# Attention stage without loops, a searched order, and the exponentials' scale in a register

### What does this kernel compute?

```python
x = x + 0.5 * ffn(layernorm(x))
x = x + attn(layernorm(x))     # 16 heads of 16, causal
x = x + 0.5 * ffn(layernorm(x))
# attn
scores = einsum('bhqd,bhkd->bhqk', q, k) / sqrt(16)
scores = where(causal, -1e9, scores)
ctx = einsum('bhqk,bhkd->bhqd', softmax(scores), v)
```

### What was edited?

The bodies and their loops are gone: every engine has one straight program over 16 pairs x 20 steps. The points of units and turns are one table, `ITEM_POINTS`, with two places at each tile (before and after the products). `PV_POINTS` is another list, `LEAD` is 24 in place of 21, and the last chunk's turn now comes three units later than that chunk's last unit, among the next pair's units. SyncE loads the next pair's q, k and v once the rows of the third chunk have been sent. ScalarE loads the exponentials' scale into a register once, and each exponential names that register in place of a 128x1 tensor. Bank 1 is no longer an exception for a body's last tile.

```diff
-LEAD = 21
+LEAD = 24
-PV_POINTS = (3, 1, 2, 1, 1, 0, 2, 1, 2, 1, 3, 2, 2, 1, 1, 0, 1, 2, 2, 2)
-TURN_DELAY = (2, 7, 3)
-OWN_POINTS = (1, 2, 3, 8, 9, 12, 13, 15, 15, 16, 19, 21, 22, 25, 27, 28, 29, 31, 33, 34, 39)
-AHEAD_POINTS = (39, 41, 41, 44, 46, 47, 51, 52, 52, 54, 56, 57, 59, 62, 63, 66, 68, 68, 71, 73, 75, 77, 77)
+PV_POINTS = (1, 1, 2, 1, 2, 1, 3, 2, 3, 2, 2, 0, 1, 0, 1, 0, 2, 2, 3, 1)
+TURN_DELAY = (2, 7, 4, 3)
+ITEM_POINTS = (5, 5, 14, 20, 22, 24, 24, 28, 32, 37, 41, 48, 49, 55, 55, 61, 67, 73, 73, 76, 77, 78, 78, 85,
+              89, 94, 95, 102, 102, 107, 111, 118, 119, 126, 129, 129, 138, 138, 143, 145, 145, 152, 152, 159)
...
+        def items(pair, s, j):
+            found, use = [], len(AHEAD) + pair * S_USES
+            for (d, x), point in zip(PERIOD, ITEM_POINTS):
+                if pair + d == ALL_PAIRS:
+                    continue
+                if point // 2 == 4 * s + j:
+                    found.append((point % 2, pair + d, x, use))
+                use += 1
+            return found
...
 # SyncE
+                                if x == ("turn", 2):
+                                    wait(sp, se.pv_done, pair * STEPS)
+                                    if last:
+                                        load_ctx(sp, 0, 0)
+                                    else:
+                                        load_pair(sp, 1 - pair % 2, pair + 1)
...
 # ScalarE
+                scale_now = act.alloc_register("exp_scale")
+                act.reg_load(scale_now, exp_scale[0:1, 0:1].bitcast(U32))
...
-                            nc.scalar.activation(probs[:, g % P_SLOTS, j, c0:CH], st_ps[bank(k)][:, c0:CH], ACT.Exp,
-                                                 scale=exp_scale[:, 0:1]).then_inc(se.exp_done, 1)
+                        nc.scalar.activation(probs[:, g % P_SLOTS, j, c0:CH], st_ps[bank(k)][:, c0:CH], ACT.Exp,
+                                             scale=scale_now).then_inc(se.exp_done, 1)
...
-                body(0, first=True)
-                with act.Fori(1, BODIES - 1) as it:
-                    body(it)
-                body(BODIES - 1, last=True)
...
 # TensorE
+                for g in range(ALL_STEPS):
+                    pair, s = divmod(g, STEPS)
+                    for j in range(4):
+                        scores(g, j)
+                        max_pass(pair, s, j, 0)
+                        if j == PV_POINTS[s] and g >= PV_LAG:
+                            products(g - PV_LAG)
+                        max_pass(pair, s, j, 1)
...
-                body(0, first=True)
-                with pe.Fori(1, BODIES - 1) as it:
-                    body(it)
-                body(BODIES - 1, last=True)
```

More of the change, by code:

```diff
@@ L49 @@
 PAIRS = HEADS // 2
-BODY_PAIRS = 2
-BODIES = BATCH * PAIRS // BODY_PAIRS
+ALL_PAIRS = BATCH * PAIRS
 QCH = SEQ // CH
@@ L499, in build @@
         last_unit = {i: max(n for n, x in enumerate(units) if x[1] // TPC == i) for i in range(QCH)}
[L501 to L512, removed]
+        PERIOD, due = [], []
+        for n in range(2 * UNITS):
+            PERIOD.append((n // UNITS, units[n % UNITS]))
+            due += [(n + TURN_DELAY[i], n // UNITS, i) for i in range(QCH) if last_unit[i] == n % UNITS]
+            PERIOD += [(d, ("turn", i)) for at, d, i in due if at == n]
+        PERIOD = PERIOD[PERIOD.index((0, units[LEAD])):PERIOD.index((1, units[LEAD]))]
+        AHEAD = [x for d, x in PERIOD if d == 1]
+        assert len(PERIOD) == S_USES and len(ITEM_POINTS) == S_USES and S_USES % 2 == 0
         chunk_of = [i for i in range(QCH) for _ in range(2 * i + 2)]
@@ L528, in step_slots @@
             return out
[L530 to L537, removed]
         def diagonal(s):
             return chunk_of[s] * TPC <= step_slots(s)[0][0]
-        body_steps = [(u, s) for u in range(BODY_PAIRS) for s in range(STEPS)]
-        LOAD_STEP = AHEAD_POINTS[0] // 4
+        ALL_STEPS = ALL_PAIRS * STEPS
         OUT_PROJ_STEP = STEPS - 6
-        EXPS, NSTEP = 4 * len(body_steps), len(body_steps)
+        EXPS = 4 * STEPS
+        def items(pair, s, j):
[7 more added lines that the diff above has]
+            return found
+        ends = [pair * STEPS + s + PV_LAG for pair in range(ALL_PAIRS) for s in range(STEPS)
+                if s + 1 == STEPS or chunk_of[s + 1] != chunk_of[s]]
         def bank(k):
-            return 1 if k == EXPS - 1 else k % ST_BANKS
+            return k % ST_BANKS
         def bank_free(k):
-            return next(n for n in range(k - 1, k - EXPS, -1) if bank(n % EXPS) == bank(k)) + 1
+            return k - ST_BANKS + 1
         EARLY = [0] * 15 + [1] * 3 + [0]
@@ L1093, in store @@
                                  ctx_out[:, i % 2, :]).then_inc(ctx_st[i % 2], 16)
[L1095 to L1115, removed]
                 sp_rows(sp, 0, 1, AHEAD.index(("turn", 1)))
@@ L1119, in _ @@
                 sp.wait_ge(sa.v_st, NCH * 64)
[L1120 to L1123, removed]
+                for pair in range(ALL_PAIRS):
+                    last = pair == ALL_PAIRS - 1
+                    for s in range(STEPS + (PV_LAG if last else 0)):
+                        g = pair * STEPS + s
+                        for j in range(4):
+                            for _, owner, x, use in items(pair, s, j) if s < STEPS else ():
+                                if x[0] == "turn":
+                                    sp_rows(sp, owner % 2, x[1], use)
+                                if x == ("turn", 2):
[4 more added lines that the diff above has]
+                                        load_pair(sp, 1 - pair % 2, pair + 1)
+                            if j == PV_POINTS[s % STEPS] and g in ends:
+                                n = ends.index(g)
+                                if last and n == len(ends) - 2:
+                                    wait(sp, sc.ctx_n, 1)
+                                    load_ctx(sp, 0, 1)
+                                store(n // QCH, n, n % QCH)
                 for sem in ctx_st:
@@ L1128, in _ @@
             def _(pool):
[L1129 to L1144, removed]
-                    body(it)
-                body(BODIES - 1)
+                for g in range(ALL_STEPS):
+                    s = g % STEPS
+                    if not diagonal(s):
+                        continue
+                    i = chunk_of[s]
+                    for par in range(2):
+                        kb, _, c0 = step_slots(s)[2 * par]
+                        w = (kb - TPC * i + 1) * P - c0
+                        pool.wait_ge(se.exp_done, 4 * g + 2 * par + 2)
+                        pool.sem_inc(se.gate_pool, 1)
+                        view = probs[:, g % P_SLOTS, 2 * par:2 * par + 2, c0:c0 + w]
+                        nc.gpsimd.affine_select(out=view, in_=view, compare_op=ALU.is_ge, fill=0.0,
+                                                base=c0 - (kb - TPC * i) * P, pattern=[[0, 2], [1, w]],
+                                                channel_multiplier=-1).then_inc(se.mask_done, 1)
             @block.vector
@@ L1151, in _ @@
                     dve_early(n)
[L1153 to L1157, removed]
-                                i = x[1] if x[0] == "turn" else x[1] // TPC
-                                owner = pair if buf == u else pair + 1
-                                dve_item(buf, x, pair * S_USES + len(AHEAD) + use, (len(AHEAD) + use) % 2, owner * QCH + i)
@@ L1162, in _ @@
-                with dve.Fori(0, BODIES - 1) as it:
-                    body(it, False)
-                body(BODIES - 1, True)
+                for pair in range(ALL_PAIRS):
+                    for s in range(STEPS):
+                        for j in range(4):
+                            for _, owner, x, use in items(pair, s, j):
+                                i = x[1] if x[0] == "turn" else x[1] // TPC
+                                dve_item(owner % 2, x, use, use % 2, owner * QCH + i)
@@ L1166, in _ @@
             @block.scalar
             def _(act):
[L1168 to L1186, removed]
-                            nc.scalar.activation(probs[:, g % P_SLOTS, j, c0:CH], st_ps[bank(k)][:, c0:CH], ACT.Exp,
-                                                 scale=exp_scale[:, 0:1]).then_inc(se.exp_done, 1)
[L1189 to L1194, removed]
-                        for n, g in enumerate(ends):
-                            if g >= NSTEP:
-                                evacuate(n)
@@ L1199, in _, with evacuate @@
-                body(0, first=True)
-                with act.Fori(1, BODIES - 1) as it:
-                    body(it)
-                body(BODIES - 1, last=True)
+                scale_now = act.alloc_register("exp_scale")
+                act.reg_load(scale_now, exp_scale[0:1, 0:1].bitcast(U32))
+                def evacuate(n):
+                    wait(act, se.pv_done, ends[n] - PV_LAG + 1)
+                    wait(act, ctx_st[n % 2], n // 2 * 16)
```

(127 more changed lines are left out.)

### Where does the old version spend its time?

How to read it: one execution, slowest core, us unless ns; L and a number is a source line. 1 busy time by engine, 2 the same in 40 slices (tenths; PEclk the granted TensorE clock), 3 DMA queues, 4 the chain that set the end, 5 groups by cost and what they waited for, 6 DMA issues and landing times.

```text
span 1675.0 us, 40078 instructions
## 1 busy us (share of the span) xinstructions
PE 1611.7 (96%) x14224; PEld 730.4 (44%) x14224; DVE 1146.3 (68%) x1747; ACT 950.0 (57%) x1704; POOL 159.7 (10%) x320
## 2 busy tenths in 40 slices
PE   7999999999999998999999989999997899999998
PEld 3555555554533333333333323333332455555554
DVE  6534554355588887887878878788987556666632
ACT  3222332322289998898988979889997222222211
POOL 4200000000011110111111111111111000000000
PEclk9999999999989999999999999999999899999999
DMA  5011103110232111221122211222212111113000
GB/s 173 1 51 50 50 0 88 50 50 0 70 83 65 48 40 52 65 59 41 45 55 65 59 37 45 58 65 59 64 43 100 51 51 51 50 50 113 13 13 13
DMA packets 115791, 89.43 MB, mean 53 GB/s; under 512 B 76080, under 2 KB 95152, under 8 KB 115632
## 3 DMA queue, kind: packets, MB, share of 16 engines
q1 hardware_dynamic: 115632, 87.20, 18.0%
HBM read 49.15 MB, written 37.75 MB: 52 GB/s over the span
## 4 chain that ended last, share of the span: by engine, by line
PE 91%; ACT 3%; issue 2%; DVE 2%; DMA 1%; SPq 0%; DVEq 0%; ACTq 0%
PE ffn_mm L403 26%; PE ffn_mm L1227 17%; PE ffn_mm L1248 14%; PE ffn_mm L389 7%; PE ffn_acc L419 7%; PE ffn_acc L571 5%; PE ffn_tr L571 5%; PE ffn_mm L670 3%; ACT probs L1187 2%; PE ffn_acc L682 2%; PE ffn_acc L491 1%; PE ffn_tr L376 1%; PE ffn_tr L576 1%; DVE qk L1308 1%; DMA qk<-ctx_scr 1%
## 5 line engine op out<-in xcount | busy, mean ns | idle before, releaser
L1187 ACT ACTIVATE probs<-ffn_mm,exp_scale 128x512 f32<-128x512 f32 (+3 forms) x1280 | 706.5, 643 | 100.2 <-PE ffn_mm L1227 94.9
L1227 PE MATMUL ffn_mm<-qk 66*32 66x512 f16 (+7 forms) x5120 | 415.9, 360 | 26.0 <-issue 20.6
L591 DVE TENSOR_REDUCE m_part<-ffn_acc 128x2 f32<-128x1024 f32 (+1 forms) x314 | 351.2, 1118 | 78.7 <-PE ffn_acc L571 45.1
L403 PE MATMUL ffn_mm<-ffn_h1h,w 128*128 128x512 f16 x1024 | 388.2, 379 | 0.0
L403 PE MATMUL ffn_mm<-ffn_h1l,w 128*128 128x512 f16 x1024 | 388.1, 379 | 0.0
L591 DVE TENSOR_REDUCE m_part<-ffn_tr 128x2 f32<-128x1024 f32 (+3 forms) x326 | 328.0, 1006 | 30.2 <-PE ffn_tr L576 15.5
L1248 PE MATMUL ffn_mm<-probs,v 128*32 128x512 f32 (+3 forms) x2560 | 308.8, 540 | 3.3 <-POOL probs L1140 0.8
L449 ACT ACTIVATE ffn_h2h<-ffn_mm 128x512 f16<-128x512 f32 x128 | 76.6, 598 | 300.2 <-PE ffn_mm L403 299.1
L1227 PEld LDWEIGHTS ffn_mm<-qk 66*32 66x32 f16 (+1 forms) x5120 | 132.0, 94 | 255.2 <-ACT probs L1187 137.5
L456 DVE SCALAR_TENSOR_TENSOR ffn_h2l<-ffn_mm,ffn_h2h 128x512 f16<-128x512 f32 x128 | 86.5, 687 | 191.9 <-ACT ffn_h2h L449 191.9
L1140 POOL TENSOR_SCALAR_AFFINE_SELECT probs<-probs 128x256 f32<-128x256 f32 (+1 forms) x256 | 109.4, 428 | 739.5 <-ACT probs L1187 739.4
(11 more groups left out here) (104 smaller groups left out, 1089.8 us busy)
## 6 DMA issues: line engine op xcount, KB each, us to landing
qk<-qk_scr SPq DMA_DIRECT2D x256, 64.0 KB, 2.6
ctx_scr<-ctx_out SPq DMA_DIRECT2D x64, 256.0 KB, 2.8
qk<-ctx_scr SPq DMA_DIRECT2D x64, 256.0 KB
v_scr<-v_pad SPq DMA_DIRECT2D x32, 256.0 KB, 2.9
v<-v_scr SPq DMA_DIRECT2D x16, 512.0 KB, 4.5
x_res<-L_attn_x SPq DMA_DIRECT2D x8, 512.0 KB, 3.9
qk_scr<-qk_hi SPq DMA_DIRECT2D x32, 128.0 KB, 1.8
qk_scr<-qk_lo SPq DMA_DIRECT2D x32, 128.0 KB, 1.8
```

What stands on the lines that cost most here:

```text
L403: ins = nc.tensor.matmul(f.mm[:, m % 4, :], w1[:, kt, m * P:(m + 1) * P], part[:, kt, :], start=(kt == 0 and part is f.h1h), stop=(kt == H ...
L591: nc.vector.tensor_reduce(m_part[u][:, t, :, r], s_ps[slot][:, :, 0:w], AX.X, ALU.max).then_inc(sb.s_done, 1)
L1187: nc.scalar.activation(probs[:, g % P_SLOTS, j, c0:CH], st_ps[bank(k)][:, c0:CH], ACT.Exp, scale=exp_scale[:, 0:1]).then_inc(se.exp_done, 1)
L1227: ins = nc.tensor.matmul(st_ps[bank(k)][c:c + 32, c0:CH], k_part(u, h, rows, slice(kb * P + c, kb * P + c + 32)), q_part(u, h, rows, slice ...
```

### How fast was the old version?

| what | us |
|---|---|
| time, median of 3 runs (range) | 1677.49 (1674.79 to 1678.34) |
| the profiled execution's own time | 1676.74 |
| its span | 1675.0 |
| TensorE busy | 1611.7 |
| VectorE busy | 1146.3 |
| ScalarE busy | 950.0 |
| exponentials (1280 instructions), busy | 706.5 |

### What happened to the run time?

Change in run time: -3.7%.

The changed kernel takes 1614.12 us (median; 1610.67 to 1615.76), the kernel before 1676.4 us in the same comparison: a ratio of 0.9625, 95% interval 0.9605 to 0.9645, or 62 us less. The profiled execution took 1615.76 us, its span is 1613.9 us.

What follows compares the result with a forecast made beforehand. The prediction took ScalarE as the limit inside a body, loop turns between bodies, and VectorE's maxima afterwards. Turns' 35 us plus 51 us from shorter pairs made 86 us, so 1590 us, range 1560 to 1635.

Steps and rivals of the forecast that it cites:

- the sum: Whole kernel: 35 us from the loop's turns plus 51 us from shorter pairs, 86 us saved, so 1590 us.
- Turns of the loop: Between bodies of the attention stage: five turns lose 6 to 7 us each, about 35 us, which straight-line code removes.
- The row transfer: At each loop turn, 1.64 us on the chain before the issue pause; straight code gives it a whole chunk's lead.
- The slow restart: After each turn's pause the clock restarts slowly; with ScalarE's 4.15 us wait, estimated 6 to 7 us lost per turn.
- The 17 us that straight code might have cost: Long straight code starves TensorE's instruction stream: 3.25 us of issue once per pair, 1694 us without other gain; slower 0.03.
- Price of the exponential: Attention-stage exponentials on ScalarE: reading the scale from SBUF costs about 75 ns each; without it ScalarE needs 39.3 us per pair.
- The check by 21 exponentials in 11.78 us: Back-to-back exponentials on ScalarE at 0.55 us each, against 0.47 us after an evacuation without a scale tensor, supporting the 75 ns.
- ScalarE sets the pace inside a body: Attention stage between turns: ScalarE is the limit, busy 95.50 of 104 us, or 45.3 us of a 49.3 us pair.
- VectorE takes over at 42.9 us: Attention stage after the change: VectorE's maxima become the limit; pairs last about 46 us, gaining 16 x 3.2 = 51 us.
- the idle share that ScalarE had: Attention-stage body: ScalarE busy 95.50 of 104 us; the same idle share on 42.9 us was to give about 46 us.
- The register as the source of that gain: ScalarE's exponentials: a register costing what a constant costs sheds 96 us, 6 us per pair; otherwise about 1642 us.

### Why was the prediction right about the direction and the range, and wrong about the limit behind the exponential?

The 62 us have two causes. The larger is the loops: removing them alone, with the old order and the scale tensor, took the kernel from 1675.7 to 1638.4 us: 37 us. The remaining 24 us, to 1614.1, came only from the cheaper exponential and the new order together: the scale in a register alone took 8 us, the new order alone added 3. With the old order and the register the kernel took 1630.3 us, near the upper end of the range of 1560 to 1635. So 16 of the 62 us come from the order, for which the sum has no term, and that 1614 us lies well inside the range is in part luck.

- **Turns of the loop, forecast 35 us: right.** A pair with a turn lasted 55 to 57 us and one without 49.23; the five turns made 34 us, and the kernel without loops gained 37. The row transfer that was counted among the losses stands at the same place in that kernel, and no wait for it shows there. The slow restart that was assumed is in the trace: the granted clock averages 0.61 in the 6 us after the pause. The 17 us that straight code might have cost for its instructions did not appear.
- **Price of the exponential, forecast 75 ns and ScalarE down to 39.3 us per pair: right.** The busy time of the exponentials fell from 706.5 to 605.8 us, 79 ns for each of 1280, and ScalarE works 0.835 x 47.35 = 39.5 us per pair. The check by 21 exponentials in 11.78 us gives 0.56 us each and not 0.55, which changes nothing in the sum. The Trainium skill, "ScalarE: Activation LUTs", section "What ACT_TABLE_LOAD costs", says that each operand read from a pointer to one value per partition adds about 93 ns. The trace agrees: with a register in the pointer's place the mean of one 128x512 exponential fell from 706 to 606 ns, by 100.
- **ScalarE sets the pace inside a body: in the order of before this held for a small part only.** With the loops gone and the old order, taking 6 us of work per pair off ScalarE shortened the pair by 0.46 us, from 49.02 to 48.56, and in the kernel before the exponentials were 0.5% of the chain of waits from 664 to 1080 us.
- **VectorE takes over at 42.9 us, so a pair lasts 46 us and the stage gains 51 us beyond the turns: this step failed.** It took only busy times of ScalarE and VectorE for limits and left TensorE out, whose busy share in the records is 0.98 to 1.00 in every kernel without loops, at pairs from 46.42 to 49.02 us. The sum has a slip too: the idle share that ScalarE had, put on 42.9 us, gives 42.9 x 49.3 / 45.3 = 46.7 us, and so 42 us in place of 51. The pair ended at 47.35 us. With half of each reduction left out, VectorE's busy share fell from 92% to 57% and the pair only to 46.42. With the work unchanged and 16 more changes between 32-column and 64-row tiles on TensorE, it rose to 48.78. So the limit after the change is TensorE's order: its streaming plus 0.09 us for each change of tile kind, 54 of them per pair, and VectorE adds up to 0.93 us by holding score buffers. The cost shows in single tiles as well: a start follows that of a tile of 512 columns after 0.32 us across a change and after 0.23 us within a kind. Beyond the turns the stage gained 24 us in place of 51; with 37 us from the loops in place of 35, that is the distance from 1590 us to 1614.
- **The register as the source of that gain: half the story.** In the old order, with its 70 changes of tile kind, the pair stayed at 48.56 us even with fast exponentials (a tenth of that chain of waits was VectorE's reductions); with the slow exponentials, the new order stayed at 48.98 us, and 21.2% of its chain of waits was exponentials. Each limit hid the other, which is why neither part is worth much alone.

The Trainium skill, "TensorEngine Tiling (Array Packing)", section "Tiling Modes", says that changing the tiling mode, and not just the tile, drains TensorE. The trace agrees: weight loads that follow such a change start only when the tile before them has streamed, where those within one mode run beside it, and parting eight couples of units cost 1.43 us per pair.

What is not settled: how the 46.42 us with half reductions divide between streaming, changes of tile and small waits; only the 0.09 us per change was isolated. Nor is it shown why both orders end at 49 us with slow exponentials, when ScalarE is busy for some 45.6 us of it, or how much of the old order's 48.56 us is VectorE's.

### What carries over to other kernels?

When the busiest engine runs at 92% and others stand close behind, price an improvement of it against the floor of each of the others, and count for TensorE what its busy share can't show: how often its order goes from one tile shape to another. Group matmuls of one tile shape as far as their PSUM buffers allow; a place in the order that looks even for the consumer can cost TensorE two changes. A loop's turn is worth looking at in the chain of waits: its cost is the pause and the slower clock behind it.

### What did the runs show of the hardware?

- A scale in a register costs an exponential no more than none: 606 ns for 128x512 (706 with the scale tensor), against 614 to 622 ns for an evacuation without a scale tensor and 687 to 689 ns with one.
- Each change between 128x32 and 64x128 tiles cost TensorE 0.09 us (1.43 us for 16 of them): the weight load of about 0.1 us does not run beside the stream before it.
- The turn of a loop on all engines cost 55.65 - 49.23 = 6.4 us here, of which 3.25 us were an issue pause; how the rest divides between what came before it and a clock of 0.61 for the 6 us behind it was not measured; 16 pairs of straight code showed no such pause.
